# Three products of a narrow weight tile stacked into one, with the end of the front moved behind a barrier

## The edit

The three passes of the 42-row rest become one product: both operands are laid out as a stack of 126 rows. The hidden units stand in it as high (rows 0 to 41), high again (42 to 63), low (64 to 105) and the rest of the second high (106 to 125); the weights as high, low, high and low, so that each row meets its partner. ACT and DVE write the first and third place, and SP copies the second and fourth from the first by two transfers in each slot; the weights come stacked from memory. The last four batches' third norm is finished after the barrier. The four order lists are new, too. In the front, the copy of the folded weight comes behind the first norm's first apply, and one semaphore that covered seven loads becomes four.

```diff
-WEIGHT_LOADS = (32, 64, 80, 112, 112, 144)
+WEIGHT_LOADS = (32, 64, 80, 112, 112, 128)
+REST_AGAIN = GATE_REST - FFN_REST
+REST_ROWS = GATE_REST + FFN_REST + FFN_REST - REST_AGAIN
+REST_PLACES = ((0, 0, FFN_REST), (1, FFN_REST, GATE_REST), (0, GATE_REST, GATE_REST + FFN_REST), (1, GATE_REST + FFN_REST, REST_ROWS))

 PE_ORDER (feed-forward part of a slot)
-    ("scores", 3), ("mix", 2), ("value", 1), ("down", 0), ("unit", 0, 5), ("value", 2), ("turn", 0, 2), ("turn", 0, 1),
-    ("down", 1), ("unit", 0, 4), ("turn", 0, 3), ("turned", 3, 0), ("turn", 0, 0), ("down", 2), ("turned", 3, 1),
+    ("scores", 3), ("mix", 2), ("value", 1), ("down", 0), ("unit", 0, 4), ("unit", 0, 5), ("value", 2), ("down", 1),
+    ("turn", 0, 2), ("turn", 0, 1), ("turned", 3, 0), ("turn", 0, 0), ("turn", 0, 3), ("down", 2), ("turned", 3, 1),
 ACT_ORDER: ("rest_high",) stands behind ("value", 0); DVE_ORDER: ("rest_low",) stands behind ("out", 2)

 the matmuls of a down projection
-                    for k in range(2):
-                        j = 2 * i + k
-                        rows = P if j < FFN_TILES - 1 else FFN_REST
+                    for j in range(2 * i, min(2 * i + 2, FFN_TILES - 1)):
                         for t in range(TILES):
                             for a, w in PASSES:
...
+                    if i == 2:
+                        pe.wait_ge(rest_low, f + 1)
+                        pe.wait_ge(rest_moved, f * 32 + 32)
+                        for t in range(TILES):
+                            last = pe.matmul(acc[:, t, :], rest_parts[0:REST_ROWS, t * P:(t + 1) * P], W.rest[0:REST_ROWS, :],
+                                             start=False, stop=True, skip_group_check=True)

 SP, in each slot with a feed-forward, behind the store of the first chunk
+                    sp.wait_ge(rest_high, f + 1)
+                    at = 0
+                    for part, a, b in REST_PLACES:
+                        if part:
+                            sp.dma_start(rest_parts[a:b].bitcast(FP32), rest_parts[at:at + b - a].bitcast(FP32)).then_inc(rest_moved, 16)
+                            at += b - a

 ACT and DVE make the stack's first and third places
+                elif kind == "rest_high":
+                    act.wait_ge(rest_read, f + 1)
+                    wait(act, h_used, f * 3 + 1)
+                    act.copy(rest_parts[0:FFN_REST, :], gates[0:FFN_REST, FFN_TILES - 1, :]).then_inc(rest_high, 1)
+                elif kind == "rest_low":
+                    dve.wait_ge(rest_high, f + 1)
+                    dve.tensor_tensor(rest_parts[GATE_REST:GATE_REST + FFN_REST, :], gates[0:FFN_REST, FFN_TILES - 1, :],
+                                      rest_parts[0:FFN_REST, :].bitcast(FP32), ALU.subtract).then_inc(rest_low, 1)

 end of the front, second quad, on DVE (the norms were applied and stored here before)
+                    for j in range(QUAD):
+                        add_cross(j)
+                        if j < QUAD - 1:
+                            N.take_stats(dve, j)
+                        if j > 0:
+                            N.aggregate(dve, j - 1)
 end of the front on SP
-            sp.wait_ge(x2_stored, BATCH * 16)
-            sp.wait_ge(y_stored, BATCH * 16)
+            sp.wait_ge(x2_stored, QUAD * 16)
+            sp.wait_ge(y_stored, QUAD * 16)
+            sp.wait_ge(mask_in, 16)
             sp.wait_ge(T["y_loaded"], 16)
+            W.move_rest(sp)
 behind the barrier
+                if isinstance(s.n, int) and s.n == -1:      # DVE
+                    N.take_stats(dve, N.COUNT - 1)
+                    N.aggregate(dve, N.COUNT - 1)
+                if isinstance(s.n, int) and s.n == 0:
+                    for j in range(N.COUNT):
+                        N.apply(dve, j)
+                if isinstance(n, int) and n == 0:           # SP
+                    for j in range(N.COUNT):
+                        N.store(sp, j)
+                    sp.wait_ge(N.y_stored, N.COUNT * 16)
 PE, ahead of the first slot: the wait for the cleared column moves to the first unit
-                    pe.wait_ge(cleared, 2)

 the front's start
-            dve.wait_ge(folded_ready, 1)
-            dve.tensor_copy(hidden_w[:], bank[0][1][:, :, 0:MEMORY]).then_inc(folded, 1)
...
-                    layer_norm(0, 0, lambda j: dve.wait_ge(x_in[j], 16))
+                    layer_norm(0, 0, lambda j: dve.wait_ge(x_in[j], 16), fold)
-                    pe.wait_ge(weights_in, 16 * 7)
+                    pe.wait_ge(read_in, 16)
```

More of the change, by code:

```diff
@@ L234, in __init__ @@
         self.up = two("w_up", [P, HALVES, W1_COLS])
-        self.down = two("w_down", [P, FFN_TILES, DIM])
+        self.down = two("w_down", [P, FFN_TILES - 1, DIM])
+        self.rest = ctx.enter_context(nc.sbuf_tensor("w_rest", [P, DIM], FP32R))
+        self.rest_moved = ctx.enter_context(nc.semaphore("w_rest_moved"))
         self.staging = ctx.enter_context(nc.sbuf_tensor("staging", [P, self.STAGING], FP32))
@@ L270, in split_views, with move_rest @@
         pieces = [[(s[:, k:k + 2], self.down[0][:, k:k + 2], self.down[1][:, k:k + 2])] for k in (0, 2)]
-        return pieces + [[(s[0:rows, k], self.down[0][0:rows, k], self.down[1][0:rows, k])
-                          for k, rows in ((FFN_TILES - 2, P), (FFN_TILES - 1, FFN_REST))]]
+        last, rest = FFN_TILES - 2, s[0:REST_ROWS, FFN_TILES - 1]
+        return pieces + [[(s[:, last], self.down[0][:, last], self.down[1][:, last]),
+                          (rest, self.rest[0:REST_ROWS], rest.bitcast(FP32R))]]
+    def move_rest(self, sp):
+        sp.wait_ge(self.low, LAYER_PIECES)
+        low = self.staged(len(LAYER_COLS) - 1)[:, FFN_TILES - 1]
+        for part, a, b in REST_PLACES:
+            if part:
+                sp.dma_start(self.rest[a:b].bitcast(FP32), low[a:b]).then_inc(self.rest_moved, 16)
     def stage(self, sp, blk):
@@ L288, in stage @@
         else:
[L289 to L292, removed]
+            sp.dma_start(dst, self.D["w_down"].rearrange("(k p) n -> p k n", p=P)).then_inc(self.loaded, 16)
     def split_high(self, act, blk, piece):
@@ L355, in fetch @@
             else:
-                dst, cols = self.down[part][:], cols.rearrange("p (k n) -> p k n", k=FFN_TILES)
-            sp.dma_start(dst.bitcast(FP32), cols).then_inc(self.fetched[blk], 16)
-def front(nc, T, D, W):
+                cols = cols.rearrange("p (k n) -> p k n", k=FFN_TILES)
+                for of, a, b in REST_PLACES:
+                    if of == part:
+                        sp.dma_start(self.rest[a:b].bitcast(FP32), cols[a:b, FFN_TILES - 1]).then_inc(self.fetched[blk], 16)
@@ new lines, in fetch, with __init__, take_stats, aggregate @@
+                dst, cols = self.down[part][:], cols[:, 0:FFN_TILES - 1]
+            sp.dma_start(dst.bitcast(FP32), cols).then_inc(self.fetched[blk], 16)
+class LastNorm:
+    COUNT = BATCH // 2
+    def __init__(self, nc, ctx, D, gates, res, W, half):
+        self.D, self.half = D, half
+        self.x = [gates[:, TILES * j:TILES * j + TILES, :] for j in range(self.COUNT - 1)] + [res[:]]
+        self.st = []
+        at = HALVES * 3 * GROUP
+        self.mv = [W.staging[:, at + 4 * j:at + 4 * j + 4].rearrange("p (t c) -> p t c", t=TILES) for j in range(self.COUNT)]
+        at += 4 * self.COUNT
+        self.rstd = [W.staging[:, at + TILES * j:at + TILES * j + TILES] for j in range(self.COUNT)]
+        self.stats, self.moments, self.floored, self.root = (ctx.enter_context(nc.semaphore(f"last_{name}"))
+                                                             for name in ("stats", "moments", "floored", "root"))
+        self.added, self.x2_stored, self.normed, self.y_stored = (ctx.enter_context(nc.semaphore(f"last_{name}"))
+                                                                  for name in ("added", "x2_stored", "normed", "y_stored"))
+        self.passed = ctx.enter_context(nc.semaphore("last_passed"))
+    def take_stats(self, dve, j):
+        dve.wait_ge(self.added, j + 1)
+        for t in range(TILES):
+            last = dve.bn_stats(self.st[j][:, t, :], self.x[j][:, t, :])
+        last.then_inc(self.stats, 1)
+    def aggregate(self, dve, j):
+        wait_apart(dve, self.stats, j + 1, self.passed)
+        for t in range(TILES):
+            last = dve.bn_aggr(self.mv[j][:, t, :], self.st[j][:, t, :])
+        last.then_inc(self.moments, 1)
+    def take_root(self, pool, j):
+        wait_apart(pool, self.moments, j + 1, self.passed)
+        pool.tensor_scalar(self.mv[j][:, :, 1], self.mv[j][:, :, 1], EPS, None, ALU.add).then_inc(self.floored, 1)
+        pool.wait_ge(self.floored, j + 1)
+        pool.tensor_tensor(self.rstd[j], self.mv[j][:, :, 1], self.half[:, 0:TILES], ALU.pow).then_inc(self.root, 1)
+    def apply(self, dve, j):
+        dve.wait_ge(self.root, j + 1)
+        dve.wait_ge(self.x2_stored, self.COUNT * 16)
+        for t in range(TILES):
```

(103 more changed lines are left out.)

74 lines of the change are left out of this document (36 added, 38 removed).

## The computation

```python
x = x + memory_read(layernorm(x))
x = x + cross_attention(layernorm(x), ctx)
def ffn_layer(x, g, bln, W1, b1, W2, b2):
    xn = layernorm(x) * g + bln
    a, gate = jnp.split(xn @ W1 + b1, 2, -1)       # 682 columns each
    return a * gelu(gate) @ W2 + b2                # 682 rows: 5 tiles of 128 and a rest of 42
def stack(x):
    for i in range(6):
        x = attn_layer(shift_tokens(x), ...) + x
        x = ffn_layer(shift_tokens(x), ...) + x
    return x
x = x + stack(layernorm(x))
```

## Baseline

| what | value |
|---|---|
| time, median of 3 runs | 2722.44 us (2721.55 to 2726.76) |
| the profiled execution's own time, span in its profile | 2721.06 us, 2719.2 us |
| busy: PE, PEld, DVE, ACT, POOL | 97%, 85%, 84%, 76%, 51% |
| chain that ended last | PE 85%, DVE 3%, DMA 3%, issue 2% |
| granted clock of TensorE, mean | 0.99 |

### Profiler output for the unedited kernel

How to read it: one execution, slowest core, us unless ns; L and a number is a source line. 1 busy time by engine, 2 the same in 40 slices (tenths; PEclk the granted TensorE clock), 3 DMA queues, 4 the chain that set the end, 5 groups by cost and what they waited for, 6 DMA issues and landing times.

```text
span 2719.2 us, 78074 instructions
## 1 busy us (share of the span) xinstructions
PE 2634.4 (97%) x25352; PEld 2318.9 (85%) x25352; DVE 2288.1 (84%) x7689; ACT 2061.2 (76%) x6056; POOL 1391.6 (51%) x1438
## 2 busy tenths in 40 slices
PE   8879999999999999999999999999999999999996
PEld 6668888888888888888888888888888888888885
DVE  5568988888998988899888989988998988888883
ACT  4357887877888787788878878877887877787773
POOL 5345555554554555455454545545554554555550
PEclk9989999999999999999999999999999999999998
DMA  5212223414222333322244232244223242210110
GB/s 163 88 40 74 86 77 107 149 60 148 89 86 80 136 109 120 100 88 84 80 142 155 68 105 90 78 144 145 89 68 112 89 139 94 70 33 25 40 28 22
DMA packets 145508, 251.72 MB, mean 93 GB/s; under 512 B 20158, under 2 KB 84168, under 8 KB 144072
## 3 DMA queue, kind: packets, MB, share of 16 engines
q1 hardware_dynamic: 144664, 249.36, 28.0%
q10 hardware_dynamic: 688, 0.39, 0.0%
HBM read 137.72 MB, written 80.55 MB: 80 GB/s over the span
## 4 chain that ended last, share of the span: by engine, by line
PE 85%; DVE 3%; DMA 3%; issue 2%; ACT 1%; SPq 1%; POOL 1%; DVEq 0%; ACTq 0%; POOLq 0%
PE ring L970 28%; PE ring L1020 14%; PE acc L995 10%; PE acc L1035 8%; PE score L1057 7%; PE ring L1070 6%; PE ring L984 5%; PE mix L1084 4%; PE mix L1088 1%; PE mix L1086 1%; DMA xn<-res 1%; PE ring L1004 1%; PE ring L954 1%; DMA staging<-in_w_next 1%; DMA y_scratch<-res 1%
## 5 line engine op out<-in xcount | busy, mean ns | idle before, releaser
L970 PE MATMUL ring<-w_qkv,xT 128*128 128x512 f32 x3456 | 894.6, 401 | 2.3 <-DVE xT L1323 1.1
L970 PEld LDWEIGHTS ring<-w_qkv,xT 128*128 128x128 f32 x3456 | 621.4, 189 | 129.0 <-issue 1.8
L1184 ACT ACTIVATE probs<-probs,shift 128x128 f32<-128x128 f32 x1536 | 595.7, 390 | 60.0 <-DVE shift L1422 59.2
L1250 POOL TENSOR_SCALAR sums_sq<-sums_sq 128x8 f32<-128x8 f32 x384 | 108.4, 282 | 830.1 <-DVE sums_sq L1341 821.5
L1422 DVE CUSTOM_DVE_ANT_0 probs<-score,mask,query_scale 128x128 f32<-128x128 f32 x1536 | 438.9, 347 | 51.3 <-PE score L1057 47.4
L1020 PE MATMUL ring<-nT,w_up 128*128 128x256 f32 x3168 | 404.5, 280 | 3.6 <-issue 3.6
L1020 PEld LDWEIGHTS ring<-nT,w_up 128*128 128x128 f32 x3168 | 391.7, 188 | 18.9 <-issue 4.1
L1202 ACT COPY probsT<-ring 128x512 f32<-128x512 f32 x384 | 222.8, 593 | 154.8 <-issue 147.4
L1133 ACT ACTIVATE with_sin<-ring 128x512 f32<-128x512 f32 x384 | 227.8, 593 | 141.1 <-PE ring L970 140.9
L1259 POOL TENSOR_TENSOR sums_sq<-sums_sq,half 128x8 f32<-128x8 f32 x192 | 322.3, 1679 | 16.0
L1256 POOL TENSOR_TENSOR query_scale<-sums_sq,half 128x8 f32<-128x8 f32 x192 | 318.5, 1659 | 22.1 <-POOL sums_sq L1250 12.0
(11 more groups left out here) (117 smaller groups left out, 4496.2 us busy)
## 6 DMA issues: line engine op xcount, KB each, us to landing
w_parts_scratch<-staging SPq DMA_DIRECT2D x120, 519.0 KB, 3.0
staging<-in_w_next SPq DMA_DIRECT2D x60, 519.0 KB, 4.8
w_qkv<-w_parts_scratch SPq DMA_DIRECT2D x20, 1536.0 KB, 9.0
v_mid<-v SPq DMA_DIRECT2D x192, 128.0 KB, 2.3
w_up<-w_parts_scratch SPq DMA_DIRECT2D x20, 640.0 KB, 5.9
y_in<-y_scratch SPq DMA_DIRECT2D x48, 256.0 KB, 3.0
res<-y_scratch SPq DMA_DIRECT2D x48, 256.0 KB, 2.7
y_scratch<-res SPq DMA_DIRECT2D x40, 256.0 KB, 3.2
```

Of the source, the lines that this page charges most:

```text
L970: last = pe.matmul(bank(item)[:], xT[a][:, h, t * P:(t + 1) * P], w_qkv[w][:, h, c, g, :], start=(h == 0 and (a, w) == PASSES[0]), stop=(h ...
L1184: last = act.activation(probs[:, k, cols], probs[:, k, cols], ACT.Exp, bias=shift[:, k, i:i + 1], scale=-1.0, accum_out=sums[:, k, i:i + 1])
```

## Forecast, written ahead of the run

The prediction took TensorE to set the time where the change acts. From 2722.4 us it took off 28 for the stack, 4 at the barrier and 2 at the start, giving 2688 us, with a range of 2678 to 2702 us.

## On the chip

The kernel now needs 1.6% less time.

The changed kernel takes 2678.36 us (median of 4 runs, 2674.16 to 2680.5), the one before 2721.99 us on the same chip; the ratio is 0.9836, with a 95% interval of 0.982 to 0.9852. That is 44 us less, where 34 were forecast, and just inside the lower edge of the stated range. The profiled execution took 2676.29 us with a span of 2674.4 us.

The account below looks back on a forecast made before the run.

Parts of the forecast that it names:

- TensorE sets the time, so work taken off it shortens a slot: In the 1000 to 1400 us stretch, TensorE is busy 396.85 of 400 us; removed work shortens a slot almost one for one.
- The stack is worth 28 us, priced as four matmuls less per slot at 0.138 to 0.158 us: In the 48 slots, 192 of the 42-row tile's 288 matmuls go: 26.5 to 30.3 us, taken as 28.
- 4 us at the barrier and 2 us at the start: Moving four norms saves 4 of TensorE's 8.2 us barrier wait; a first norm not waiting for the fold saves 2.
- The new lists are worth nothing: The new order lists gain 0 us, as TensorE has only 3 us of idle time in 400 to win.
- The copies are hidden: Each slot's two small copies land 2.3 us after issue, behind two down projections and several transpositions, so should be hidden.
- The way to a slower kernel that had been named: Copies or new lists make TensorE wait some 1.5 us in each of 48 slots: 72 us, giving 2760; chance of slower 0.02.

## Afterwards

### Why the prediction was right in direction and 10 us too small

The main cause of the measured gain is the stacked rest: two matmuls of 126 rows in each slot for six of 42. Added alone, with the one load of the last layer issued ahead of its copies, it took the kernel from 2724.6 to 2690.3 us (ratio 0.9882, 0.9866 to 0.9899); an ordinary slot went from 52.36 to 51.60 us. The changed front and barrier alone took it from 2722.6 to 2716.8 us (0.9983, 0.9973 to 0.9993). The two sum to 40.2 of the 43.6 us gained, if parts add. Some 4 us more came with the new lists in the filling slots, before the first feed-forward. Each of these parts is known to a few us only. The lists also keep the stack's gain: without them the changed kernel took 2737.1 us, more than before.

- **TensorE sets the time, so work taken off it shortens a slot.** Right. It is busy for 394.64 of 400 us after, and an ordinary slot of the first five layers is 0.78 us shorter.
- **The stack is worth 28 us, priced as four matmuls less per slot at 0.138 to 0.158 us.** This term was mis-sized; it measured 34 us. By the interval of the time alone 28 would just be possible, but the slots decide: 0.76 us less in each, or 36 us in 48, where 28 us are 0.58 in each; some 2 us of the 36 went at the barrier. The failed step is the mean busy time as a price. Matmuls overlap, so what counts is the step from one's start to the next one's, and in the old group that was long only where the rows went from 128 to 42 and back: 206 and 221 ns on going in and 203 on coming out, 286 ns more than even steps, and 114 in between. The first of the long steps stood in the account of the 128-row matmuls, which stay. By busy time all of the old group less the new one is 45.5 - 19.5 = 26 us; by steps the whole down projection went from 4.58 to 3.87 us per slot, and 0.71 x 48 = 34. With all six matmuls kept and merely widened to 128 rows the kernel fell to 2707.5 us (0.995), 15 us for no work removed. The weight loads themselves took as long (medians of 184 ns at 42 rows and 188 at 128); at the change of rows the next one started 204 ns after the running matmul and not 3. The Trainium skill, "TensorE: Matmul & The Clock Gate", in "Step-by-step: what each phase is for", says that a weight load's time goes with its columns and that "row count K doesn't matter". By that rule, the trace agrees for the time of the load itself.
- **4 us at the barrier and 2 us at the start.** The sum came close partly by luck. The wait at the barrier fell from 8.2 to 4.4 us. With the changed front alone it fell to 2.2, so the moved norms were worth 6 us and not 4; with the stack alone it rose to 10.3, a cost of 2.1 us that the sum had put at nothing; two transfers of the stack's weights at the end of the front are the likely reason. The front's last product ended 3.4 us earlier, where 2 were forecast. The front alone gave 5.8 us in the total: the first feed-forward began 11.0 us earlier, but each ordinary slot became 0.09 us longer, for a reason that stays open.
- **The new lists are worth nothing.** This step failed most, though the sum hardly shows it. It looked only for idle time to win in the full middle, where TensorE has 3 us of it in 400. In the filling slots, from the first transposition behind the barrier to the first feed-forward, it took 97.7 us before, 96.5 with the changed kernel and the old lists, and 92.6 with the new ones: 4 us that the sum had put at nothing. Nor did it ask what the stack does to the old lists. Stack and old lists together took 2741.6 us, 19 us slower than before: in the last layer the load of x2, the front's result that is added there, was issued 16.5 us into the slot and not 3.8, GpSimd waited 14.1 us for it with the rotations behind it, and a slot took 60.25 us for 52.65. The new lists put that addition behind three rotations; it waits 1.6 us, and slots of the last layer take 51.58 us. Issuing the load ahead of the copies, with the old lists, cured it as well: 1.3 us of wait and 51.97 us.
- **The copies are hidden.** Right for the product that reads them: no wait of TensorE at the stack's matmuls is in the trace of after. The cost was another instruction's, in the same queue behind the copies. The way to a slower kernel that had been named was 1.5 us in each of 48 slots; the one that the lists prevent is about 8 us in each of six.

What moving one list alone does is as telling. With the stack alone and only GpSimd's item moved, the last layer's slots fell to 52.13 us, but ordinary ones grew from 51.61 to 52.47, and the time was 2721.8 us, no different from before: its addition now ran together with VectorE's subtraction for the down projection, which took 1.51 us for 0.70. The Trainium skill, "SBUF — State Buffer", in "SBUF: two separate sides", says that VectorE, with two inputs from SBUF, and a GpSimd instruction that reads SBUF take a shared pair of ports as an exclusive lock. By that rule, the trace agrees: the subtraction had two inputs in SBUF, began 0.33 us after the addition and finished 0.55 us after it, and all 46 that ran beside the addition in that run finished so. In the changed kernel only 2 of 96 such subtractions were slowed by one of GpSimd's two additions to the residual. Which of the other three lists' moves takes up this collision was not tried alone.

Still open are the slots behind the layer switches, which take 54.4 to 57.4 us in the changed kernel against 54.5 to 55.3 before, 7 us more over the four. In the worst TensorE waits 3.9 us with the mix behind it, and in one of them ScalarE had stood 4.96 us for the load of the next raw chunk, whose split stands ahead of the copy that the mix needs. In the runs with the old lists these slots scatter from 54.2 to 58.6 us, so neither the lists nor the stack's transfers are shown to be the cause. The last slot with attention fell from 46.3 to 40.9 us, 5.4 us of the gain, but it fell to between 41.2 and 44.0 us in every run, with or without the stack and the lists, so that this belongs to no one part either.

### What to carry to other kernels

Price a group of small matmuls by the steps from start to start, the ones into and out of the group included, and not by the mean of its busy time. Here the steps nearly doubled between 128 and 42 rows, though not between 128 and 126, so stacking passes into one full-height product, or just padding the rows with zero weights, paid more than its count of instructions says. A new wait in an in-order queue is paid by whatever stands behind it, so read for each kind of slot, the rare ones too, what the queue issues next and who waits for that. When parts are measured alone, look for terms that cancel, as the barrier's did here. And when a change comes with new orders of work, work out what it would do under the old ones, since the orders may be what makes it pay.

### What the runs showed of the hardware

- TensorE, 256 columns: 113 to 122 ns from start to start at 128, 126 and 42 rows alike, but 206 and 221 ns for the first two steps from 128 to 42 rows, and 203 ns from 42 back to 128.
- The next weight load started 3 ns after the start of the running matmul at 128 rows throughout and from 128 to 126, but 204 ns after it from 128 to 42 and 201 ns after it from 42 to 128.
- Running the same six matmuls over 128 rows and not 42 made the kernel 0.5% faster (ratio 0.995).
- VectorE's subtraction of 128 x 512 from SBUF took 0.70 us alone and 1.51 us beside a GpSimd addition of 1.29 us, and ended 0.55 us after the addition whether it had begun with it or 0.49 us behind.
- Ordinary slots became 0.09 us longer when only the front and the place of its buffers changed; the median step in the down projection was then 118 ns and not 114.
